# Column mix of a criss-cross attention kernel: each 128-channel product made as two 64-channel products

**Profile.** How to read it: one execution, slowest core, us unless ns; L and a number is a source line. 1 busy time by engine, 2 the same in 40 slices (tenths; PEclk the granted TensorE clock), 3 DMA queues, 4 the chain that set the end, 5 groups by cost and what they waited for, 6 DMA issues and landing times.

```text
span 487.1 us, 14472 instructions; the slowest of 8 cores (483.7 to 487.1 us)
## 1 busy us (share of the span) xinstructions
PE 476.9 (98%) x5138; PEld 450.6 (93%) x5138; DVE 322.2 (66%) x529; ACT 197.8 (41%) x605; POOL 100.3 (21%) x133
## 2 busy tenths in 40 slices
PE   8999999899999999999999999999999999999997
PEld 3699998589999999999999999999999999999997
DVE  3899998876676665566555566666666556666662
ACT  4499997677777777421111111111111211111110
POOL 6444444844433300100000000000010100000000
DMA  7999894847677679877777877777788887777433
GB/s 213 325 321 324 267 306 160 199 121 178 178 185 177 179 183 226 210 217 207 209 210 227 223 225 214 222 213 216 209 214 220 221 212 220 208 230 221 166 131 131
DMA packets 39765, 103.71 MB, mean 213 GB/s; under 512 B 5648, under 2 KB 11792, under 8 KB 39696
## 3 DMA queue, kind: packets, MB, share of 16 engines
q1 hardware_dynamic: 39696, 102.78, 74.5%
HBM read 80.35 MB, written 22.41 MB: 211 GB/s over the span
## 4 chain that ended last, share of the span: by engine, by line
PE 92%; DMA 3%; POOL 1%; issue 1%; SPq 1%; DVE 1%; ACT 0%; DVEq 0%; ACTq 0%; POOLq 0%
PE bank L574 16%; PE bank L586 14%; PE bank L665 14%; PE bank L666 14%; PE bank L670 14%; PE bank L467 4%; PE bank L491 3%; PE bank L484 3%; PE bank L487 3%; PE bank L502 3%; PE bank L520 2%; DMA xa<-xt 2%; DMA xc<-x 1%; PE bank L472 1%; POOL k_cols L447 1%
## 5 line engine op out<-in xcount | busy, mean ns | idle before, releaser
L665 PE MATMUL bank<-mix_hi,w_v_hi 128*128 128x384 f32 x384 | 131.3, 342 | 0.0
L666 PE MATMUL bank<-mix_hi,w_v_lo 128*128 128x384 f32 x384 | 129.0, 336 | 0.0
L940 DVE TENSOR_TENSOR mix_sum<-bank,mixed 128x384 f32<-128x384 f32 (+2 forms) x100 | 76.2, 825 | 50.5 <-PE bank L586 50.2
L574 PE MATMUL bank<-pt_cols,xc 128*128 128x96 f32 x768 | 91.9, 276 | 1.7 <-DMA xc<-x 0.5
L574 PEld LDWEIGHTS bank<-pt_cols,xc 128*128 128x128 f32 x768 | 88.5, 192 | 3.0 <-issue 2.7
L670 PE MATMUL bank<-mix_lo,w_v_hi 128*128 128x384 f32 x384 | 82.3, 335 | 0.0
L983 DVE SCALAR_TENSOR_TENSOR xo<-bank,bias_out,xo 128x384 f32<-128x384 f32 x96 | 56.9, 612 | 31.9 <-PE bank L670 31.9
L457 POOL TENSOR_TENSOR e_in<-e_in,factor_t 96x384 f32<-96x384 f32 x24 | 20.1, 839 | 259.6 <-DMA e_in<-row_exps 232.5
L759 ACT COPY pt_rows<-bank 128x288 f32<-128x288 f32 x24 | 9.6, 402 | 157.0 <-PE bank L467 157.0
L586 PEld LDWEIGHTS bank<-pt_rows,xr 32*128 32x128 f32 x2304 | 66.6, 187 | 6.2 <-issue 6.1
L665 PEld LDWEIGHTS bank<-mix_hi,w_v_hi 128*128 128x128 f32 x384 | 72.1, 188 | 0.1
(11 more groups left out here) (67 smaller groups left out, 521.7 us busy)
## 6 DMA issues: line engine op xcount, KB each, us to landing
xc<-x SPq DMA_DIRECT2D x96, 192.0 KB, 3.4
xr<-x SPq DMA_DIRECT2D x96, 192.0 KB, 4.7
xo<-xt SPq DMA_DIRECT2D x24, 768.0 KB, 7.0
out<-xo SPq DMA_DIRECT2D x23, 768.0 KB, 4.2
xa<-xt SPq DMA_DIRECT2D x22, 768.0 KB, 9.8
row_exps<-e_rows SPq DMA_DIRECT2D x24, 144.0 KB, 3.2
e_in<-row_exps SPq DMA_DIRECT2D x24, 144.0 KB, 4.4
xa<-xt SPq DMA_DIRECT2D x8, 192.0 KB, 5.9
```

The lines of the kernel that those rows point to most:

```text
L574: last = nc.tensor.matmul(bank[B_Z[s]][:, k * H:(k + 1) * H], xc[n % XC][:, k * P:(k + 1) * P], pt_cols[i % 2][:, s * H:(s + 1) * H], star ...
L665: nc.tensor.matmul(y, w_v[0][:, k, cols], mix_hi[g % 2][:, k, :], start=k == 0, stop=False)
L666: nc.tensor.matmul(y, w_v[1][:, k, cols], mix_hi[g % 2][:, k, :], start=False, stop=False)
L940: return nc.vector.tensor_tensor(mix_sum[g % 2][:, :, cols], bank[C_Z[r]][:, 0:KC * W].rearrange("c (k w) -> c k w", k=KC)[:, :, at], mixe ...
```

**Starting point.**

| | before |
|---|---|
| time, median of 3 runs | 489.74 us (487.44 to 490.98) |
| span of the profiled execution, slowest core | 487.1 us |
| TensorE matmul busy (PE) | 476.9 us, 98% |
| TensorE weight load busy (PEld) | 450.6 us, 93% |
| VectorE busy (DVE) | 322.2 us, 66% |
| ScalarE busy (ACT) | 197.8 us, 41% |
| GpSimd busy (POOL) | 100.3 us, 21% |
| granted TensorE clock, every core | 1.000 |

**Task.**

```python
q = einsum('bhwc,cd->bhwd', x, Wq) + bq        # d = 64
k = einsum('bhwc,cd->bhwd', x, Wk) + bk
v = einsum('bhwc,cd->bhwd', x, Wv) + bv        # 512 channels
sv = einsum('bhwc,bgwc->bhwg', q, k)           # along the column, diagonal masked
sh = einsum('bhwc,bhuc->bhwu', q, k)           # along the row
a = softmax(concatenate([sv, sh], axis=-1), axis=-1)
yv = einsum('bhwg,bgwc->bhwc', a[..., :H], v)
yh = einsum('bhwu,bhuc->bhwc', a[..., H:], v)
y = (yv + yh) * gamma + x
```

**Change tried.**

`mix_cols` makes each 128-channel product as two products of 64 channels. The first writes PSUM partitions 0 to 63, the second 64 to 127 of the same bank and the same columns; each loads half of the former stationary tile and streams the whole moving tile of 96 columns. The semaphore is raised after the last of the eight products of a column.

```diff
+MIX_COLS = 64
...
                 for k in range(KC):
-                    last = nc.tensor.matmul(bank[B_Z[s]][:, k * H:(k + 1) * H], xc[n % XC][:, k * P:(k + 1) * P],
-                                            pt_cols[i % 2][:, s * H:(s + 1) * H], start=True, stop=True)
+                    for at in range(0, P, MIX_COLS):
+                        last = nc.tensor.matmul(bank[B_Z[s]][at:at + MIX_COLS, k * H:(k + 1) * H],
+                                                xc[n % XC][:, k * P + at:k * P + at + MIX_COLS],
+                                                pt_cols[i % 2][:, s * H:(s + 1) * H], start=True, stop=True)
                 last.then_inc(col_mixed[s], 1)
```

**Effect.** The edit saved 1.1% of the run time.

| | before | after |
|---|---|---|
| time, median | 489.02 us (487.44 to 490.98, 4 runs) | 483.4 us (483.11 to 483.91, 4 runs) |
| ratio to before, 95% interval | | 0.9894 (0.9863 to 0.9925) |
| span of the profiled execution, slowest core | 487.1 us | 482.0 us |
| spans of the eight cores | 483.7 to 487.1 us | 475.4 to 482.0 us |
| PE busy, slowest core | 476.9 us | 466.2 us |

The change makes the kernel about 1.1% faster, 5.2 us (0.0106 x 489); 12.7 us had been forecast.

A forecast was written before the change was run, and what follows sets the result against it. Stage B was taken as bound by TensorE: about 24 us saved in the mix, about 6 us lost to tile shape changes, and of the rest 13 us kept, so 477 us, 8 times in 10 within 467 to 528 us.

The forecast's parts named there:

- The stage is bound by TensorE, and the mix by the load of 128 columns: Stage B: TensorE busy all 20 of 20 us; in the mix, the load's 128 columns set 112 ns.
- A pair of halves takes 80 ns because the column tiles load and stream side by side: Stage B's mix: a pair takes 80 ns in place of 112, saving 0.77 us a step, about 24 us over 32.
- the turns: Matmuls with 96 stationary and 96 moving columns, at 80 ns each, read as what 96 moving columns need.
- The forecast's opposite case: Mix: column tiles don't overlap, a pair takes 160 ns against 112, 37 us added, 527 us; chance of slower 0.32.
- Changes of tile shape cost about 0.2 us a step: Between turn and mix in stage B: about 0.1 us for each change, two a step, about 6 us in all.
- 26 steps keep 0.5 us each and the last eight hardly shorten, so 13 us: Stage B: the 26 steps before the last eight might each keep 0.5 us, 13 us in all, so 477 us.
- the term for the end of the stage: Last eight steps of stage B: hardly shorten, as ScalarE is busy 14.95 of 20 us and DMA share reaches 0.94.

**Why the prediction had the sign right and the size wrong.**

**Where the time went, outright.** The steady steps gained nearly what was forecast, and almost half of it was given back where stage B ends. There the DMA engines, which already had a share of 0.94 from 180 us on, must bring the same columns of `x` to a TensorE that arrives 10.4 us earlier, and beside them TensorE's own instructions, of which it now uses a block of 256 in 5.9 us in place of 11.0 us. Without the 18 loads of `x` columns of the last six steps the changed kernel ran at 0.9738 of before in place of 0.9894, and the kernel before at 0.9963. The change is thus worth 11.0 us where transfers don't hold it up, and 5.2 us where they do.

**The stage is bound by TensorE, and the mix by the load of 128 columns: right.** A variant of the kernel before that streams only 48 of the 96 moving columns still took 112 ns a record while the clock was at 1.00. The Trainium skill ("TensorE: Matmul & The Clock Gate", section "LDWEIGHTS (loading the stationary operand)") puts a load at its columns divided by 1.2, in ns: 107 for 128 and 53 for 64. The runs agree, with 112 and 54.5 ns.

**A pair of halves takes 80 ns because the column tiles load and stream side by side: the number held, the reason did so only in part.** A column tile is the half of the array's columns that holds one half's 64 channels, and a pair is the two half records that take the place of one. A pair took 2 x 41 = 83 ns. But 80 ns is not what one stream of 96 columns needs, as the turns had been read: with the four low halves of a column first and then the four high ones, so that neighbours lie on one column tile, a record took 54.5 ns. The turns' 80 ns fits their load of 96 columns at the same rate. Nor do the two column tiles stream side by side, or only for a small part: with half the moving columns a record fell from 41 to 29 ns. What the change wins is that the two loads of a pair overlap. One after the other they would take 2 x 54.5 = 109 ns, little less than the 112 ns of before; in the changed kernel the bound is the moving columns of the two streams. The forecast's opposite case was close to this: it had the streams follow each other, but at 80 ns each.

**Changes of tile shape cost about 0.2 us a step: right.** The variant with the low halves first keeps these changes and drops the overlap; by it they cost 0.16 us a step. The mix fell by 2.84 - 2.20 = 0.64 us; less 0.16 that is the 0.48 us a step measured, where 0.5 was forecast.

**26 steps keep 0.5 us each and the last eight hardly shorten, so 13 us: this step failed.** Its count is off by two, as 26 + 8 = 34 and the stage has 32 steps; 24 steps would have given 12 us. The steady part nearly held: the mix of step 24 began 10.4 us earlier on the slowest core. What failed is the term for the end of the stage, a loss that the sum put at nothing. From the start of step 24's mix to the end of the last one took 32.4 us in place of 27.8 us, so 4.5 us of the lead were lost, and the last mix ended 5.9 us earlier. The high DMA share had been read as a reason for less further gain and not as a wait. On the slowest core TensorE waited 1.4 us for columns there (0.9 us before) and 3.7 us for its own instructions (none before); over the eight cores the latter were 3.4 us in the mean and up to 3.9 us at once, and such gaps ended 1.35 to 1.63 us after a block of instructions landed. Behind one of them, of 2.53 us, the granted clock fell and the last 40 records took 3.47 us in place of 1.87. The prediction had none of this; it noted that the change doubles the instructions of the mix, and gave that no price. Using products of 128 channels again in the last six steps (0.9927) moved the late block into stage C and won nothing.

**One core decides.** Stage B became 7.6 us shorter as a mean of the cores, 111.2 to 103.6 us, but the lateness differs by core, from 101.6 to 106.9 us, where before the cores lay within 1.7 us. The time is that of the slowest one.

**What to carry to other kernels.**

Where matmuls with few moving columns follow loads of 128 columns, ask which of the two sets the pace: halving the moving columns, or the order of the halves, shows it. If it is the load, alternating two column tiles can hide it, here in float32 down to about the sum of the two streams.

A gain in a steady stage is to be followed to the stage's end. Count the bytes that must have landed by then, the engine's own instructions among them, and not the share of busy time; with a share near 1 there, as here, an earlier arrival can be paid back, and the slowest core sets the time. A gap inside products that wait for nothing is worth comparing with the landing times of the instruction queue's packets.

**What the runs showed of the hardware that I had not expected.**

- Products on two column tiles of the same 128 rows overlap in loads, but in streams little or not at all: 41 ns a record alternating, 54.5 ns on one tile, 29 ns alternating with half the moving columns. On four tiles of 32 rows, a record of 96 columns took 70.5 us / 2304 = 31 ns in the kernel before, less than the 41 ns that a stream takes at least if two of them fill a pair's 83 ns, so there streams do overlap. The Trainium skill ("TensorEngine Tiling (Array Packing)", section "Tiling Modes", under "Key Properties") says that tiles can load and multiply in parallel; the traces agree for the loads of column tiles and not for their streams, in float32.
- A product of 128 channels that streams 48 columns in place of 96 ran at 112 ns for one step, and then the granted clock went from 1.00 to 0.50 (the lower of the two levels, 1.2 GHz), although TensorE had been busy 6.21 of 6.50 us and then 9.68 of 10 us. 24 records took 5.25 us in place of 2.84, and the kernel 574.9 us in its one run. Doing less made it slower by 86 us.
- TensorE stood still inside a group of products that wait for nothing, until 1.35 to 1.63 us after a block of 16 KB had landed on its instruction queue. After 8 of the 48 records of the last step's mix this happened on every core, for 0.8 to 3.9 us while the DMA engines were full, and with 18 loads fewer on five of the eight, for 0.4 to 1.6 us. In the kernel before, which uses a block in 11.0 us in place of 5.9 us, it did not happen in this stage.
